# Fetching the mixing rows of the four chosen experts by indirect transfers instead of a transposed choice times a table

## The chip, the cores and the metric

One Trainium2 chip, one core. The metric is the device time of one execution in microseconds (us); lower is better. Engines are named as the profile names them: PE (TensorE), PEld (its weight loads), DVE (VectorE), ACT (ScalarE), POOL (GpSimd), SP (SyncE). An added q (POOLq, SPq) means the engine's own instruction queue, which also issues transfers.

## The reference

x has 4 batches of 512 tokens with 256 channels. After a layer norm, xn goes two ways, and both results are added to x:

```
# recurrence
gate = sigmoid(xn @ Wf.T); v = silu(xn @ Wi.T) * (1 - gate)
o = scan(o = gate * o + v over time)
rec = (o * rsqrt(mean(o*o) + eps) * gnorm_w * silu(xn @ Wg.T)) @ Wo
# mixture of experts: 128 experts, 4 chosen, 8 basis blocks of 128
topk_p, topk_idx = top_k(softmax(xt @ w_router), 4)
topk_w  = topk_p / (sum(topk_p) + 1e-8)
basis   = silu(xt @ w_gate) * (xt @ w_up)        # (T, 8, 128)
p = amplitudes[...,0]**2 + amplitudes[...,1]**2
mix = p / (sum(p) + 1e-8)                        # (128 experts, 8)
mixed = einsum(mix[topk_idx], basis); down = mixed @ w_down
out = sum_e(down * topk_w * expert_scale[topk_idx]) + shared expert
```

The last three lines are linear, so that each token needs only eight numbers: coef[t, k] = the sum over its four experts e of topk_w[e] * expert_scale[e] * mix[e, k]. With them mixed = sum_k coef[k] * basis[k] is formed once for each token and multiplied by w_down once. How coef is made is what the change is about.

## The kernel before

The batch is the outer loop (b = 0 to 3), NT = 4 tiles of 128 tokens the inner one. Every engine has its program written out by hand, in a fixed order, with semaphores between the engines; nothing is planned by a scheduler. An engine that waits holds up all that stands behind it in its program.

Products are made in three terms of a high and a low part (hi*hi, hi*lo, lo*hi). A batch goes in this order on PE: `recurrence` (six products for forget, input and output gate, two halves of the channels each), four products `shared` (gate and up of the shared expert, halves 0 and 1), then `unit(b, j, u)` for the four token tiles j and the two halves u of the routed width: 12 matmuls of 512 columns each that fill gate_ps[u] and up_ps[u]. Between the units stand `square_sums` (for the RMS norm), `mix_transpose(b, j)`, `project_channels` and `project_mixed`, the transposes of the next batch's xn, and, at the end, the next batch's `router`.

DVE multiplies act and up_ps into basis[u] (L576) and forms mixed[j] with eight multiply-adds by coef (L589, L592). ACT does the activations and the high parts, POOL the low parts of gated and sha (L292), the sum of squares (L319), the powers and the next batch's xn (`normalise`). At the start POOL also issues the transfers of the routed weights: rou_hi (L300), and rou_lo as an accumulation onto the negated high part (L303), so also down_hi and down_lo.

The choice of experts before the change: at the end of batch b, `find(b + 1)` takes the eight largest of 128 logits for each tile (L521), `mark(b + 1)` replaces the four largest by a mark (L529). In batch b + 1, ACT makes the exponentials (L366); DVE makes `chosen` = exponential where the mark stands (L553); PE transposes it (`chosen_transpose`, L806); ACT copies it to SBUF (`take_chosenT`, L387); PE multiplies it by the table mixw (`coef_sums`, L812); DVE divides (`coefs`, L561 to L571). The table mixw (128 experts x 8, and a ninth column of ones, for the sum) is made once by six small DVE instructions (L637 to L648). `mix(b, 0, 0)` is the first user of coef. On PE `coef_sums` stands in batch 0 just ahead of unit(0, 0, 0), and in later batches between shared(b, 1, 0) and shared(b, 0, 1), which itself waits for ACT's activation of the first gate half (L395). `square_sums` waits for coef_ready, as both use the PSUM buffer aux. `mix_transpose(b, 0)` comes behind a wait for `mean_square(b)` (L597), which stands on DVE behind mix(b, 0, 1).

Of the kernel before, what the change touches and what calls it, by code (L numbers as in the profile page):

```python
# [19 lines left out]
P = 128  # L20


def layer_kernel(nc, x, router_w, rec_w, shared_w, routed_w, down_w, gnorm, amps, escale, out):
# [12 lines left out]
    TOPK = 4  # L36
# [4 lines left out]
    LW = NE + NQ - TOPK  # L41
    PAD = -3.0e38
    MARK = 3.0e38
# [6 lines left out]
    with ctx:  # L50
# [30 lines left out]
        mixw = sb("mixw", [P, NK + 1])  # L81
# [13 lines left out]
        logits = sb("logits", [P, NT, LW])  # L95
        marked = sb("marked", [P, NT, LW])
        top8 = sb("top8", [P, NT, NQ])
        keys = sb("keys", [P, NT, NQ])
# [3 lines left out]
        chosen = sb("chosen", [P, NT, NE])  # L102
        chosenT = sb("chosenT", [P, T])
# [52 lines left out]
        consts_ready = sem("consts_ready")  # L156
# [22 lines left out]
        keys_ready = sem("keys_ready")  # L179
        negmax_ready = sem("negmax_ready")  # L180
        marked_ready = sem("marked_ready")
        exp_ready = sem("exp_ready")
        chosen_ready = sem("chosen_ready")
        chosenps_ready = sem("chosenps_ready")
        chosenT_ready = sem("chosenT_ready")
        coefps_ready = sem("coefps_ready")
# [53 lines left out]

        def rstd_at(b, k):
            return k if b == 0 else 2 + (b - 1) + k
# [14 lines left out]
        def _(sp):  # L257
# [5 lines left out]
            sp.dma_start(x_sb[1][:], x_v[1]).then_inc(x_loaded[1], 16)  # L263
            for b in range(NB):
# [10 lines left out]
        def _(pool):  # L275
# [36 lines left out]
            for w in range(2 * NU):  # L312
                pool.wait_ge(rouneg_ready, w + 1)
                rou_rest(w)
            pool.wait_ge(downneg_ready, 1)
            nc.gpsimd.dma_start(down_lo[:], down_w, accum_op=ALU.add).then_inc(downlo_loaded, 16)
            for b in range(NB):
                pool.wait_ge(state2_ready, b * DC + DC)
                nc.gpsimd.tensor_tensor(sumsq, state2[:, 0], state2[:, 1], ALU.add).then_inc(sumsq_ready, 1)  # L319
                for d in range(DC):  # L320
                    pool.wait_ge(gatedhi_ready, b * DC + d + 1)
                    low_part(gated_lo[:, d], gated[:, d], gated_hi[:, d], gatedlo_ready)
                for d in range(DC):
# [6 lines left out]
                if b < LAST:  # L330
                    normalise(b + 1)

        @block.scalar
        def _(sc):
# [20 lines left out]
            def take_logits(b):  # L355
                sc.wait_ge(router_ready, b + 1)
                nc.scalar.activation(logits[:, :, 0:NE], router_ps[b][:].rearrange("p (j e) -> p j e", j=NT),
# [6 lines left out]
            def exps(b, j):  # L364
                sc.wait_ge(negmax_ready, b + 1)
                nc.scalar.activation(expd[:, j], logits[:, j, 0:NE], ACT.Exp, bias=negmax[:, j:j + 1],  # L366
                                     accum_out=expsum[:, j:j + 1]).then_inc(exp_ready, 1)

# [15 lines left out]

            def take_chosenT(b):
                sc.wait_ge(chosenps_ready, b + 1)
                nc.scalar.activation(chosenT[:], aux[:], ACT.Copy).then_inc(chosenT_ready, 1)  # L387
# [23 lines left out]
            for b in range(NB):  # L411
                if b == 0:
# [14 lines left out]
                    for j in range(NT):  # L427
                        exps(0, j)
                    rou_negate(2)
# [8 lines left out]
                    take_chosenT(0)  # L438
# [4 lines left out]
                else:  # L443
                    for d in range(DC):
                        for j in range(d * HT, (d + 1) * HT):
                            exps(b, j)
                        forget(b, d)
                    for d in range(DC):
# [3 lines left out]
                    take_chosenT(b)  # L452
# [32 lines left out]
        def _(dve):  # L485
# [32 lines left out]
            def find(b):  # L518
                wait_apart(dve, logits_ready, b + 1)
                for j in range(NT):  # L520
                    nc.vector.max(top8[:, j], logits[:, j, 0:NE]).then_inc(top8_ready, 1)  # L521
                dve.wait_ge(top8_ready, b * NT + NT)
                nc.vector.tensor_scalar(negmax[:], top8[:, :, 0], -1.0, None, ALU.mult).then_inc(negmax_ready, 1)
                nc.vector.tensor_copy(keys[:, :, 0:TOPK], top8[:, :, 0:TOPK]).then_inc(keys_ready, 1)

            def mark(b):
                wait_apart(dve, keys_ready, b + 1)
                for j in range(NT):
                    nc.vector.match_replace(marked[:, j], keys[:, j], logits[:, j], MARK).then_inc(marked_ready, 1)  # L529
# [20 lines left out]
            def choose(b):  # L550
                dve.wait_ge(marked_ready, b * NT + NT)
                dve.wait_ge(exp_ready, b * NT + NT)
                nc.vector.scalar_tensor_tensor(chosen[:], marked[:, :, 0:NE], MARK, expd[:], ALU.is_equal,  # L553
# [432 lines left out]
```

## Time and profile before

| | us |
|---|---|
| median of 3 runs (212.87 to 212.96) | 212.9 |
| the profiled execution | 212.73 |
| its span, first to last instruction | 210.9 |
| PE busy | 204.7 (97%), 1127 matmuls |
| DVE busy | 146.0 (69%), 387 instructions |
| ACT busy | 91.4 (43%), 177 instructions |
| POOL busy | 57.9 (27%), 62 instructions |

Ends of matmuls are modelled, so that neighbouring ones overlap in the trace; the distance between two starts tells the pace. In the timelines a row gives the start in us from the span's start, the time covered, the engine, the line, the operation, output<-input, shapes and count, and in brackets how long the engine sat idle before it and what released it.

### The profile page before, as it was taken

To read this page: it belongs to the slowest core of one execution; us is meant where nothing else is said; L and a number is where in the kernel's file an instruction comes from. 1 tells how busy PE (TensorE), PEld (TensorE's weight loads), DVE (VectorE), ACT (ScalarE), POOL (GpSimd) and SP (SyncE) were. 2 spreads that over 40 slices of the span, in tenths; PEclk is the share of its full clock that TensorE was granted. 3 is DMA by queue.
4 is the path that set the end of the run, shared out by engine and by line. 5 is a ranking of instruction groups with operands and counts; after the bars stand their busy time and mean duration, and the time that the engine had idled before them with its cause. 6 is when DMAs were issued, how large, how long until landed. Compare 5 with 4: busy or idle time off the path is not lost.

```text
span 210.9 us, 3141 instructions
## 1 busy us (share of the span) xinstructions
PE 204.7 (97%) x1127; PEld 174.7 (83%) x1127; DVE 146.0 (69%) x387; ACT 91.4 (43%) x177; POOL 57.9 (27%) x62
## 2 busy tenths in 40 slices
PE   7999989999999999999999999999999999999994
PEld 7899778788897878888898778888899778888883
DVE  2777779779585937678677756687688563666764
ACT  2579973233249453116129654213417773221120
POOL 1631276660000083490000065192000038020000
PEclk9999999999999999999999999999999999999999
DMA  4999991000000200000001020000001000000001
GB/s 127 375 410 240 169 165 36 3 25 2 25 28 25 78 23 3 0 0 25 28 9 41 0 99 5 0 2 25 27 1 50 2 0 3 0 2 25 3 25 50
DMA packets 7040, 11.36 MB, mean 54 GB/s; under 512 B 1008, under 2 KB 5232, under 8 KB 7024
## 3 DMA queue, kind: packets, MB, share of 16 engines
q0 software_dynamic: 1440, 5.51, 10.9%
q1 hardware_dynamic: 5008, 5.51, 7.6%
q10 hardware_dynamic: 576, 0.14, 0.4%
q8 instruction: 9, 0.15, 0.3%
q14 instruction: 7, 0.06, 0.1%
HBM read 9.05 MB, written 2.10 MB: 53 GB/s over the span
## 4 chain that ended last, share of the span: by engine, by line
PE 72%; ACT 11%; DVE 9%; issue 3%; DMA 3%; SPq 1%; DVEq 0%
PE gate_ps L797 20%; PE up_ps L797 19%; PE proj L726 9%; PE wide L719 9%; DMA rec_st<-rec_w 3%; PE wide L742 3%; ACT L375 2%; DVE mixed L592 2%; PE up_ps L726 2%; PE aux L812 2%; DVE si L537 2%; DVE state L541 2%; ACT si L375 1%; PE wide L734 1%; ACT th L371 1%
## 5 line engine op out<-in xcount | busy, mean ns | idle before, releaser
L405 ACT ACTIVATE act<-gate_ps 128x512 f32<-128x512 f32 x32 | 19.1, 598 | 76.7 <-PE gate_ps L797 76.7
L592 DVE SCALAR_TENSOR_TENSOR mixed<-basis,coef,mixed 128x128 f32<-128x128 f32 x112 | 41.4, 370 | 4.0
L576 DVE TENSOR_TENSOR basis<-act,up_ps 128x512 f32<-128x512 f32 x32 | 22.0, 688 | 26.7 <-ACT act L405 26.7
L319 POOL TENSOR_TENSOR state<-state 128x512 f32<-128x512 f32 x4 | 5.1, 1276 | 86.1 <-ACT state L383 86.1
L797 PE MATMUL gate_ps<-rou_hi,xT_hi 128*128 128x512 f32 x64 | 26.6, 416 | 0.0
L797 PE MATMUL gate_ps<-rou_hi,xT_lo 128*128 128x512 f32 x64 | 25.3, 396 | 0.0
L797 PE MATMUL up_ps<-rou_hi,xT_hi 128*128 128x512 f32 x64 | 25.3, 395 | 0.0
L797 PE MATMUL up_ps<-rou_hi,xT_lo 128*128 128x512 f32 x64 | 25.2, 394 | 0.0
L797 PE MATMUL up_ps<-rou_lo,xT_hi 128*128 128x512 f32 x64 | 25.2, 394 | 0.0
L797 PE MATMUL gate_ps<-rou_lo,xT_hi 128*128 128x512 f32 x64 | 25.1, 392 | 0.0
L719 PE MATMUL wide<-xT_hi,rec_hi 128*128 128x512 f32 (+1 forms) x40 | 15.7, 391 | 0.0
L288 POOL TENSOR_SCALAR xn<-x_sb,mv,rstd 128x256 f32<-128x256 f32 x12 | 15.2, 1280 | 0.6 <-POOL rstd L285 0.6
L719 PE MATMUL wide<-xT_hi,rec_lo 128*128 128x512 f32 (+1 forms) x40 | 15.4, 384 | 0.0
L719 PE MATMUL wide<-xT_lo,rec_hi 128*128 128x512 f32 (+1 forms) x40 | 15.3, 383 | 0.0
L797 PEld LDWEIGHTS gate_ps<-rou_hi,xT_lo 128*128 128x128 f32 x64 | 12.1, 189 | 2.8
L797 PEld LDWEIGHTS up_ps<-rou_hi,xT_lo 128*128 128x128 f32 x64 | 12.0, 188 | 2.8
L797 PEld LDWEIGHTS up_ps<-rou_hi,xT_hi 128*128 128x128 f32 x64 | 12.0, 188 | 2.8
L797 PEld LDWEIGHTS up_ps<-rou_lo,xT_hi 128*128 128x128 f32 x64 | 12.0, 188 | 2.8
L797 PEld LDWEIGHTS gate_ps<-rou_hi,xT_hi 128*128 128x128 f32 x64 | 12.1, 189 | 2.6
L797 PEld LDWEIGHTS gate_ps<-rou_lo,xT_hi 128*128 128x128 f32 x64 | 12.1, 189 | 1.7
L719 PE MATMUL wide<-xT_hi,sha_hi 128*128 128x512 f32 x30 | 12.5, 415 | 0.5 <-ACT sha_act L395 0.5
L719 PE MATMUL wide<-xT_hi,sha_lo 128*128 128x512 f32 x30 | 11.8, 394 | 0.0
(185 smaller groups left out, 464.2 us busy)
## 6 DMA issues: line engine op xcount, KB each, us to landing
rou_hi<-routed_w POOLq DMA_DIRECT2D x4, 512.0 KB, 6.4
rou_lo<-routed_w POOLq DMA_DIRECT2D x4, 512.0 KB, 7.0
out<-out_sb SPq DMA_DIRECT2D x16, 128.0 KB, 1.7
x_sb<-x SPq DMA_DIRECT2D x3, 512.0 KB, 3.6
rec_st<-rec_w SPq DMA_DIRECT2D x3, 256.0 KB, 5.6
down_hi<-down_w POOLq DMA_DIRECT2D x1, 640.0 KB, 8.1
down_lo<-down_w POOLq DMA_DIRECT2D x1, 640.0 KB, 6.2
x_sb<-x SPq DMA_DIRECT2D x2, 256.0 KB, 3.9
```

The source lines that it names most:

```text
L288: nc.gpsimd.tensor_scalar(xn[:, j], x_sb[b % 2][:, j], mv[:, j, 0:1], rstd[:, j:j + 1], ALU.subtract, ALU.mult).then_inc(xn_ready, 1)
L319: nc.gpsimd.tensor_tensor(sumsq, state2[:, 0], state2[:, 1], ALU.add).then_inc(sumsq_ready, 1)
L375: nc.scalar.activation(si[:, d], input_ps[b][d][:], ACT.Silu).then_inc(si_ready, 1)
L405: nc.scalar.activation(act[u][:], gate_ps[u][:], ACT.Silu).then_inc(act_ready[u], 1)
L537: nc.vector.scalar_tensor_tensor(inflow[:, d], th[:, d], -1.0, si[:, d], ALU.add, ALU.mult).then_inc(inflow_ready, 1)
L541: nc.vector.tensor_tensor_scan(state[:, d], decay[:, d], inflow[:, d], 0.0, ALU.mult, ALU.add).then_inc(state_ready, 1)
L576: nc.vector.tensor_tensor(basis[u][:], act[u][:], up_ps[u][:], ALU.mult).then_inc(basis_ready[u], 1)
L592: nc.vector.scalar_tensor_tensor(m[:], basis[u][:, k * P:(k + 1) * P], c, m[:], ALU.mult, ALU.add).then_inc(mix_steps, 1)
L719: last = nc.tensor.matmul(ps, a, c, start=(n == 0), stop=(n == len(terms) - 1))
L726: last = nc.tensor.matmul(ps, a, c, start=(start and n == 0), stop=(stop and n == len(terms) - 1))
L742: last = nc.tensor.matmul(router_ps[b][:, j * NE:(j + 1) * NE], xT[:, k, j * P:(j + 1) * P], router_sb[:, k], start=(k == 0), stop=(k == K ...
L797: last = nc.tensor.matmul(ps[:], part[:, k, s], r[:, w, k], start=(k == 0 and n == 0 and r is rou_hi), stop=(k == KC - 1 and n == 1 and r ...
```

## The change

The table, now 128 x 8, is stored once into a DRAM tensor by SP. `mark` becomes `rank`: DVE finds the positions of the eight largest logits (`max_index`), and the differences of the four largest to the largest; ACT exponentiates those (`top_exps`), and DVE makes the four shares of a token from them (`shares`). POOL fetches, for each token tile and each of the four ranks, the 128 table rows (32 bytes each) that the positions name: 16 indirect transfers a batch (`pick`). DVE's `coefs` multiplies rows and shares and sums over the four. `chosen_transpose`, `coef_sums`, `take_chosenT` and `choose` go. In batch 0 the picks stand between POOL's other work, tile by tile; in later batches all 16 stand behind `normalise(b + 1)` and ahead of that batch's sum of squares. `coefs` waits for the picks of its tiles: in batch 0 for tile 0 alone, and for tiles 1 to 3 behind mix(0, 0, 1), ahead of mean_square(0); in later batches for all four, between shared_mul(b, 0) and shared_mul(b, 1).

```diff
@@ SP
             sp.dma_start(x_sb[1][:], x_v[1]).then_inc(x_loaded[1], 16)
+            sp.wait_ge(mixw_steps, 6)
+            sp.dma_start(table, mixw[:]).then_inc(table_stored, 16)
@@ POOL
+            def pick(b, j):
+                pool.wait_ge(rank_ready, b * NT + j + 1)
+                for e in range(TOPK):
+                    nc.gpsimd.indirect_dma_start(picked[:, j, e], None, table,
+                                                 bass.IndirectOffsetOnAxis(rank8[:, j, e:e + 1], 0)).then_inc(picked_loaded[j], 16)
...
             nc.gpsimd.dma_start(down_hi[:], down_w).then_inc(downhi_loaded, 16)
-            for w in range(2 * NU):
+            for w in range(2):
                 pool.wait_ge(rouneg_ready, w + 1)
                 rou_rest(w)
+            pool.wait_ge(table_stored, 16)
+            pick(0, 0)
+            for w in range(2, 2 * NU):
+                pool.wait_ge(rouneg_ready, w + 1)
+                rou_rest(w)
+            pick(0, 1)
             pool.wait_ge(downneg_ready, 1)
             nc.gpsimd.dma_start(down_lo[:], down_w, accum_op=ALU.add).then_inc(downlo_loaded, 16)
             for b in range(NB):
+                if b == 0:
+                    pick(0, 2)
                 pool.wait_ge(state2_ready, b * DC + DC)
                 nc.gpsimd.tensor_tensor(sumsq, state2[:, 0], state2[:, 1], ALU.add).then_inc(sumsq_ready, 1)
                 for d in range(DC):
                     pool.wait_ge(gatedhi_ready, b * DC + d + 1)
                     low_part(gated_lo[:, d], gated[:, d], gated_hi[:, d], gatedlo_ready)
+                if b == 0:
+                    pick(0, 3)
...
                 if b < LAST:
                     normalise(b + 1)
+                    for j in range(NT):
+                        pick(b + 1, j)
@@ ACT (top_exps behind the exps and forgets, ahead of inputs; in batch 0 ahead of rou_negate(2))
+            def top_exps(b):
+                sc.wait_ge(shifted_ready, b + 1)
+                nc.scalar.activation(topexp[:], shifted[:], ACT.Exp).then_inc(topexp_ready, 1)
-                    take_chosenT(b)
@@ DVE
-            def mark(b):
-                    nc.vector.match_replace(marked[:, j], keys[:, j], logits[:, j], MARK).then_inc(marked_ready, 1)
+            def rank(b):
+                for j in range(NT):
+                    nc.vector.max_index(rank8[:, j], top8[:, j], logits[:, j]).then_inc(rank_ready, 1)
+                nc.vector.tensor_tensor(shifted[:], top8[:, :, 0:TOPK], top8[:, :, 0:1].to_broadcast([P, NT, TOPK]),
+                                        ALU.subtract).then_inc(shifted_ready, 1)
-            def choose(b):
...
+            def shares(b):
+                dve.wait_ge(topexp_ready, b + 1)
+                nc.vector.reduce_sum(topsum[:], topexp[:], axis=AX.X).then_inc(topsum_ready, 1)
...
+                nc.vector.scalar_tensor_tensor(den[:], expsum[:], FFN_EPS, topsum[:], ALU.mult, ALU.add).then_inc(den_ready, 1)
...
+                nc.vector.reciprocal(deninv[:], den[:]).then_inc(deninv_ready, 1)
...
+                nc.vector.tensor_tensor(share[:], topexp[:], deninv[:].rearrange("p (j o) -> p j o", o=1).to_broadcast([P, NT, TOPK]),
+                                        ALU.mult).then_inc(share_ready, 1)
+            def coefs(b, js, k):
+                for j in range(js.start, js.stop):
+                    dve.wait_ge(picked_loaded[j], 16 * TOPK * (b + 1))
+                dve.wait_ge(share_ready, b + 1)
...
+                nc.vector.tensor_tensor(
+                    weighed[:, js].rearrange("p j e k -> p (j e) k"), picked[:, js].rearrange("p j e k -> p (j e) k"),
+                    share[:, js].rearrange("p j (e o) -> p (j e) o", o=1).to_broadcast([P, n * TOPK, NK]),
+                    ALU.mult).then_inc(weighed_ready, 1)
+                dve.wait_ge(weighed_ready, coefs_at(b, k))
+                nc.vector.reduce_sum(coef[:, js], weighed[:, js].rearrange("p j e k -> p j k e"), axis=AX.X).then_inc(coef_ready, 1)
@@ DVE order, batch 0
-                    coefs(0)
+                    coefs(0, slice(0, 1), 1)
...
                 mix(b, 0, 0)
                 mix(b, 0, 1)
+                if b == 0:
+                    coefs(0, slice(1, NT), 2)
                 mean_square(b)
@@ DVE order, later batches (choose(b) becomes shares(b))
                     shared_mul(b, 0)
-                    coefs(b)
+                    coefs(b, slice(0, NT), 1)
                     shared_mul(b, 1)
@@ PE
-            def chosen_transpose(b):
-            def coef_sums(b):
...
             def square_sums(b):
-                pe.wait_ge(coef_ready, b + 1)
+                if b == 0:
+                    pe.wait_ge(ones_ready, 1)
+                pe.wait_ge(logits_ready, b + 1)
                 pe.wait_ge(sumsq_ready, b + 1)
```

## Rows read from the trace of the kernel before

**Rows 1.** The page: busy time (share) xinstructions; granted clock in 40 slices.
```profile
PE 204.7 (97%) x1127; PEld 174.7 (83%) x1127; DVE 146.0 (69%) x387; ACT 91.4 (43%) x177; POOL 57.9 (27%) x62
PEclk9999999999999999999999999999999999999999
```

**Rows 2.** Stretch of batch 1: PE, PEld, DVE, ACT, POOL busy, clock, DMA share, GB/s.
```profile
62.40:111.60 49.20, 49.06 (x266) 41.48 (x265) 34.72 (x94) 21.02 (x43) 13.67 (x12) 1.00 0.07 22
```

**Rows 3.** Timeline of PE, batch 1.
```profile
74.38 1.06 PE L812 MATMUL aux<-mixw,chosenT 128*128 128x9 f32 x8
75.38 0.50 PE L719 MATMUL wide<-xT_hi,sha_hi 128*128 128x512 f32 x1
...
84.66 0.48 PE L797 MATMUL gate_ps<-rou_hi,xT_hi 128*128 128x512 f32 x1
...
87.54 0.27 PE L825 MATMUL aux<-ident,mixed 128*128 128x128 f32 x1
```

**Rows 4.** Timeline of ACT, batch 1.
```profile
66.02 1.28 ACT L375 ACT_TABLE_LOAD   x1
...
73.75 0.58 ACT L387 ACTIVATE chosenT<-aux 128x512 f32<-128x512 f32 x1
...
74.74 0.59 ACT L395 ACTIVATE sha_act<-wide 128x512 f32<-128x512 f32 x1
```

**Rows 5.** Timeline of DVE, batch 1.
```profile
63.40 0.28 DVE L529 MATCH_REPLACE8 marked<-keys,logits 128x132 f32<-128x132 f32 x1
...
69.88 0.67 DVE L553 SCALAR_TENSOR_TENSOR chosen<-marked,expd 128x512 f32<-128x512 f32 x1
...
78.46 0.69 DVE L559 TENSOR_TENSOR sha_act<-sha_act,wide 128x512 f32<-128x512 f32 x1 [1.84 <-PE wide L719]
...
81.49 0.69 DVE L576 TENSOR_TENSOR basis<-act,up_ps 128x512 f32<-128x512 f32 x1 [0.27 <-ACT act L405]
...
84.29 0.69 DVE L576 TENSOR_TENSOR basis<-act,up_ps 128x512 f32<-128x512 f32 x1 [0.62 <-ACT act L405]
...
86.44 0.15 DVE L597 TENSOR_SCALAR meansq<-aux 128x4 f32<-128x4 f32 x1
```

**Rows 6.** Timeline of PE, batch 0.
```profile
27.69 1.03 PE L812 MATMUL aux<-mixw,chosenT 128*128 128x9 f32 x8 [0.56 <-ACT chosenT L387]
28.58 0.48 PE L797 MATMUL gate_ps<-rou_hi,xT_hi 128*128 128x512 f32 x1
...
38.17 0.31 PE L825 MATMUL aux<-ident,mixed 128*128 128x128 f32 x1
```

**Rows 7.** Groups by line, POOL: busy us, mean ns of one, idle before.
```profile
L327 POOL TENSOR_TENSOR rpow<-meansq,neghalf 128x4 f32<-128x4 f32 x4 | 4.1, 1032 | 19.7 <-DVE meansq L597 19.7
L303 POOL DMA_DIRECT2D rou_lo<-routed_w x4 | 3.5, 865 | 8.0 <-ACT rou_lo L353 7.9
L329 POOL TENSOR_SCALAR rscale<-rpow 128x4 f32<-128x4 f32 x4 | 0.8, 195 | 0.8 <-POOL rpow L327 0.8
L311 POOL DMA_DIRECT2D down_hi<-down_w x1 | 0.5, 547 | 0.0
```

**Rows 8.** Transfers: issuing queue, count, KB each, median us from issue to landing.
```profile
out<-out_sb SPq DMA_DIRECT2D x16, 128.0 KB, 1.7
amps_sb<-amps ACTq DMA_DIRECT2D x1, 8.0 KB, 2.3
gnorm_sb<-gnorm ACTq DMA_DIRECT2D x1, 1.0 KB, 4.8
```

**Rows 9.** Timeline of DVE, the last of the table's steps.
```profile
13.67 0.29 DVE L648 TENSOR_SCALAR mixw<-power,escaled,escale_sb 128x8 f32<-128x8 f32 x1
```

**Rows 10.** Timeline of POOL, batch 0.
```profile
14.72 1.80 POOL L303 DMA_DIRECT2D rou_lo<-routed_w  x2 [3.52 <-ACT rou_lo L353]
...
28.66 1.30 POOL L319 TENSOR_TENSOR state<-state 128x512 f32<-128x512 f32 x1 [0.47 <-ACT state L383]
29.93 2.55 POOL L292 TENSOR_TENSOR gated_lo<-decay,gated_hi 128x512 fp32r<-128x512 f32 x2
```

More of the change, by code:

```diff
@@ L80, in layer_kernel @@
         escaled = sb("escaled", [P, 1])
-        mixw = sb("mixw", [P, NK + 1])
+        mixw = sb("mixw", [P, NK])
+        table = nc.dram_tensor("mix_table", [NE, NK], fp32, kind="Internal").ap()
         ones = sb("ones", [P, 1])
@@ L94, in layer_kernel @@
         xT = sb("xT", [P, KC, T])
-        logits = sb("logits", [P, NT, LW])
-        marked = sb("marked", [P, NT, LW])
+        logits = sb("logits", [P, NT, NE])
         top8 = sb("top8", [P, NT, NQ])
-        keys = sb("keys", [P, NT, NQ])
+        rank8 = sb("rank8", [P, NT, NQ], mybir.dt.uint32)
+        shifted = sb("shifted", [P, NT, TOPK])
+        topexp = sb("topexp", [P, NT, TOPK])
+        topsum = sb("topsum", [P, NT])
+        share = sb("share", [P, NT, TOPK])
+        picked = sb("picked", [P, NT, TOPK, NK])
+        weighed = sb("weighed", [P, NT, TOPK, NK])
         negmax = sb("negmax", [P, NT])
@@ L178, in layer_kernel @@
         top8_ready = sem("top8_ready")
-        keys_ready = sem("keys_ready")
+        rank_ready = sem("rank_ready")
+        picked_loaded = [sem(f"picked_loaded{j}") for j in range(NT)]
+        shifted_ready = sem("shifted_ready")
+        topexp_ready = sem("topexp_ready")
+        topsum_ready = sem("topsum_ready")
+        share_ready = sem("share_ready")
+        weighed_ready = sem("weighed_ready")
         negmax_ready = sem("negmax_ready")
-        marked_ready = sem("marked_ready")
         exp_ready = sem("exp_ready")
[L183 to L186, printed above, removed]
         den_ready = sem("den_ready")
@@ L428, in _ @@
                         exps(0, j)
+                    top_exps(0)
                     rou_negate(2)
@@ L447, in _ @@
                         forget(b, d)
+                    top_exps(b)
                     for d in range(DC):
@@ L652, in _ @@
             find(0)
-            mark(0)
+            rank(0)
             dve.wait_ge(small_loaded[2], 16)
@@ L659, in _ @@
                 if b == 0:
-                    choose(0)
+                    shares(0)
                     stats(1)
@@ L671, in _ @@
                     recur(b, 0)
-                    choose(b)
+                    shares(b)
                     gate(b, 0)
@@ L709, in _ @@
                     finish(b, 3)
-                    mark(b + 1)
+                    rank(b + 1)
                 else:
@@ L801, in unit @@
                                 last.then_inc(ready, 1)
-            def chosen_transpose(b):
-                pe.wait_ge(chosen_ready, b + 1)
-                for j in range(NT):
-                    last = nc.tensor.transpose(aux[:, j * P:(j + 1) * P], chosen[:, j], ident[:])
-                last.then_inc(chosenps_ready, 1)
-            def coef_sums(b):
-                pe.wait_ge(chosenT_ready, b + 1)
-                for j in range(NT):
-                    last = nc.tensor.matmul(aux[:, j * 16:j * 16 + NK + 1], chosenT[:, j * P:(j + 1) * P], mixw[:],
-                                            start=True, stop=True)
-                last.then_inc(coefps_ready, 1)
             def square_sums(b):
-                pe.wait_ge(coef_ready, b + 1)
+                if b == 0:
+                    pe.wait_ge(ones_ready, 1)
+                pe.wait_ge(logits_ready, b + 1)
                 pe.wait_ge(sumsq_ready, b + 1)
@@ L913, in _ @@
                     shared(b, 1, 0)
-                    coef_sums(b)
                     pe.wait_ge(shaact_ready, b * DC + 1)
```

53 lines of the change are left out of this document (14 added, 39 removed).

## The prediction

> **What bounds the kernel now.** I read the page's busy times first. PE is busy 97% of the span, and its granted clock is full in all 40 slices [rows 1]. The reader is to see there that almost nothing but PE work can be taken away with profit, and that every wait put in front of PE costs its full length. The stretch of one middle batch says the same: 49.06 of 49.20 us on PE, 34.7 on DVE, 21.0 on ACT and 13.7 on POOL [rows 2]. POOL looks free, with 35 us of idle time a batch; the question is whether they lie where the change needs them.
>
> Then I followed in the timelines the two places where coef stands in the way, one for later batches [rows 3 to 5] and one for batch 0 [rows 6, 9, 10].
>
> **What goes.** PE loses 4 transposes and 8 small matmuls a batch. In batch 0, coef_sums with the wait for chosenT ahead of it takes PE from about 27.1 (27.69 less 0.56) to 28.58, so some 1.4 us [rows 6]. In batch 1 the eight matmuls fill 74.38 to 75.38, 1.0 us. But the next product, at 75.38, may not start before ACT has ended sha_act, and that runs from 74.74 to 75.33 [rows 3, 4]. So what stands behind the removed work is an ACT chain that is just as late. It gets 0.5 us shorter by take_chosenT (0.58 of busy time, a slot of 0.47), and longer by top_exps ahead of the table load (66.02) that starts this chain: 0.2 us, estimated from the 0.2 of POOL's and DVE's tiny instructions [rows 4, 7]. DVE's choose (0.6) becomes four small instructions in shares, each 0.15 to 0.2: another 0.2 on the same chain [rows 5]. That leaves 0.1 us a later batch. The whole gain is 1.4 + 3 x 0.1 = 1.7 us, and only if nothing new is late.
>
> **What is added, and where it queues.** DVE's max_index I put at a slot of match_replace (0.28 with its value load ahead), so rank costs what mark did. The two new instructions in coefs are put at 0.25 us each, between the 0.15 of the smallest and the 0.67 of a 512-column one; 0.5 us [rows 5].
>
> The large item is POOL: 16 indirect transfers a batch, 64 in all, one behind the other. Let p be POOL's time for one pick. The trace holds no indirect transfer. From below: POOL's plain transfer of 128 rows, 0.55 us. Nearest: its accumulating one, 0.87 us, for as many rows. From above nothing in the trace bounds it well: POOL's slowest four-column instruction takes 1.03 us [rows 7], and one pick could take that and a transfer's 0.87 together, 1.9 us. A pick makes descriptors for 128 rows, as the accumulating transfer does (0.87), reads 128 positions out of SBUF (one tiny POOL instruction, 0.2), and computes 128 addresses, for which I add 0.1 by judgement. I take p = 1.15 us, and keep 0.55 and 1.9 as ends. From the end of an issue to the landing I take 1.7 us: 128 KB stores take 1.7, the 8 KB load 2.3 with its issue in it [rows 8].
>
> *Later batches, in the times of batch 1.* The first position is ready where the first match_replace ended, 63.68, or 63.6 without the copy of the keys [rows 5]. The 16 picks end at 63.6 + 16p and land 1.7 later. coefs waits for them on DVE, and behind it stand: coefs itself 0.5; shared_mul(1, 1) and the statistics of the next batch (78.46 to 81.49 less 0.27 idle, 2.76); basis and mixing of half 0 (81.49 to 84.29 less 0.62 idle, 2.18); those of half 1 (84.29 to 86.44, 2.15); meansq 0.15. The sum is 7.74 [rows 5]. PE needs meansq and mixed[0] for the transpose that it now starts at 87.54 [rows 3]. PE's stall there is
>
> 63.6 + 16p + 1.7 + 7.74 + 0.05 - 87.54 = 16p - 14.45 us.
>
> At p = 1.15 that is 3.95 us, in batch 1 and again in batch 2. The other users of that DVE work are less late: unit(1, 1, 0) at 84.66 [rows 3] needs only the first basis, 4.0 behind the landing. POOL's own work behind the picks is covered too: the sum of squares would end at 63.6 + 18.4 + 1.3 = 83.3, just ahead of square_sums, that ends at 84.66. Batch 3 has no statistics: the chain there goes over coefs 0.5, shared_mul 0.69 [rows 5], its high part and act on ACT, 0.6 each [rows 4], then basis and mixing as above (2.17 and 2.17) and meansq 0.15: about 6.9, so 16p - 15.3, or 3.1 us. The three make 11.0 us. All these waits go away below p = 0.9.
>
> *Batch 0.* POOL's program is a chain without much idle time then. It starts when the table has landed: made at 13.96 [rows 9], issued by SP (idle then) in 0.4, and landing after 4 us rather than 1.7, as small transfers took up to 4.8 in the loading stage [rows 8]; that is 18.4, where the first position is ready too. From there: 4 picks; two rou_lo issues 1.80; 4 picks; down_lo 0.85; 4 picks; sum of squares 1.30; gated_lo 2.55 [rows 10]; 4 picks; landing 1.7; then on DVE coefs 0.6 and meansq 0.15. All but the picks is 18.4 + 1.80 + 0.85 + 1.30 + 2.55 + 1.7 + 0.6 + 0.15 + 0.05 = 27.4. PE transposes mixed[0] at 38.17 [rows 6]. The stall is 27.4 + 16p - 38.2 = 16p - 10.8, at p = 1.15 7.6 us. What is late on the way, the last rou_lo by 3 us for unit(0, 0, 1) and the sum of squares by some 5, lies inside this stall, as does the 1.4 us that PE gained.
>
> *The clock.* A PE that sits idle for 4 to 7 us may be granted the half clock (1.2 GHz) when it comes back. The profile shows full clock throughout [rows 1], so it has no price; by bounds it is nothing, or one unit (12 matmuls in 2.8 us) at half pace, 2.8 us more after each long stall. I take the middle, 1.4 us, for the three stalls of about 4 us and more: 4.2 us.
>
> **The sum.** Stalls 7.6 + 11.0 = 18.6, clock 4.2: 22.8 us on the profiled 212.73, so 235.5; the median stood 0.17 above the profiled execution, so 235.7, and I say 235.5.
>
> **Against pages.** Of the picks' price: the POOL rows of direct transfers show 0.55 to 0.87 us of engine time each [rows 7], with several under way at once. The Trainium skill, DMA: Bandwidth & Descriptors, section "Anatomy of one DMA — SWDGE (gpsimd) path", says that making descriptors is a small part of a transfer's fixed 2 us or so, and that the wait for the written data to be confirmed is most of it. By that the picks would cost little each and overlap; that is the first rival below.
>
> **Rivals.**
>
> Cheap picks, ending on the other side. If making 128 descriptors costs POOL the same for an indirect transfer as for the plain one (p = 0.55), the last landing of batch 0 lets PE's transpose go at 27.4 + 8.8 = 36.2, before it is needed, and later batches are 5.6 us early. PE then keeps what it was relieved of, 1.7 us: 211.2. It decides at p = 0.6: PE is ready 1.4 us earlier, at 36.8. For it speaks the row of down_hi; against it that accumulating transfers already cost 0.87, and a list of positions has to be read besides.
>
> Middling picks, p from 0.7 to 0.95: batch 0 alone stalls, or nearly so. At 0.87, the accumulating row as it stands, 3.1 us there and none later, 216.
>
> DVE holds POOL up. While the picks of a later batch are made, DVE is more than half busy, mostly with instructions with two inputs from SBUF. If a pick must wait for the end of the one that runs (0.7 to 1.2 us each), p comes near 1.7 us: 16.4 + 2 x 12.8 + 11.9 = 53.9, with the clock 58, so 271. Against it: the sum of squares and gated_lo on POOL took 1.27 to 1.30 each, beside whatever DVE did [rows 10]. For such a lock stands the Trainium skill, SBUF — State Buffer, section "SBUF: two separate sides": the two engines share a port pair, held for a whole instruction, and descriptors written by GpSimd wait for it. By that rule picks would cost as in this rival.
>
> The clock does not fall: 231.3, or it falls for a whole unit each time: 239.9. This is within the forecast.
>
> **Chances.** The forecast (p from 0.95 to 1.45, so 219 to 255 with its clock term) 0.62; middling picks 0.17; cheap picks that end faster 0.05; about even, where the stall in batch 0 just eats the gain, 0.03; picks beyond 1.45 us 0.13. The range of 8 in 10 is 216 to 262: it reaches over most of the middling case and into the dear one. Faster by over 0.2% 0.05, within 0.2% (what this kernel's measurement can tell) 0.03, slower 0.92.
>
> **What would show it.** In the changed kernel's timeline of POOL: 64 indirect transfers, in runs of 16 from just behind rank, each about 1.15 us. In DVE's waits: the multiplication in coefs, released by transfers into picked, idle for some 8 us in batch 0 and 5 to 7 in the others. On PE: four gaps ahead of the transpose of mixed[0] (7.6, 4, 4, 3 us), and granted clock under full in slices behind them. The gaps that followed chosenT and the 12 small instructions gone, without gain. I am wrong if picks run at under 0.9 us, if they are made twice as slowly beside DVE, if the landing and not the issue is long, or if a wait for the sum of squares shows up first.

## The result and the profile after

The changed kernel takes 262.9 us (262.7 to 263.3), the one before 212.9: a ratio of 1.235 [1.233, 1.237]. Forecast were 235.5 us and a range of 216 to 262. The direction was right, but the result lies 0.9 us beyond the range, and the loss of 50 us is more than twice the 22.8 foreseen. The profiled span grew from 210.9 to 261.1.

The page of the changed kernel, busy time and slices, is the counterpart of [rows 1]:

```profile
PE 215.0 (82%) x1079; PEld 178.3 (68%) x1079; DVE 159.0 (61%) x394; ACT 89.4 (34%) x177; POOL 124.9 (48%) x126
...
PE   7798648499999892399999995199999988269995
...
PEclk9999995779999999579999998559999999558999
```

PE has 48 instructions fewer and more busy time. Four troughs stand in its row, one a batch, and behind each the granted clock falls from full to half, which [rows 1] never showed.

The chain that ended last, by engine and then by line, and the group of the picks:

```profile
PE 44%; POOL 27%; DVE 12%; issue 9%; DMA 6%; ACT 1%; SPq 1%; DVEq 0%
POOL picked L310 24%; PE gate_ps L828 15%; PE up_ps L828 14%; PE proj L757 8%; DVE weighed L598 4%; DMA picked<-mix_table,rank 4%; DMA rec_st<-rec_w 2%; PE wide L773 2%; DVE top L547 1%; DVE basis L608 1%; DVE rank L553 1%; DVE bn L514 1%; PE wide L765 1%; POOL gated_lo L300 1%; PE aux L845 1%
...
L310 POOL DMA_INDIRECT picked<-mix_table,rank x64 | 67.4, 1052 | 80.2 <-DVE rank L553 62.0
```

POOL was idle over two thirds of a batch in [rows 2], and now carries a quarter of the path. Here are the picks in POOL's timeline of batch 1, the counterpart of the prices in [rows 7]:

```profile
78.50 1.06 POOL L310 DMA_INDIRECT picked<-mix_table,rank  x1 [20.51 <-DVE rank L553]
79.87 0.98 POOL L310 DMA_INDIRECT picked<-mix_table,rank  x1 [0.30 <-issue]
81.16 0.94 POOL L310 DMA_INDIRECT picked<-mix_table,rank  x1 [0.30 <-issue]
82.41 0.94 POOL L310 DMA_INDIRECT picked<-mix_table,rank  x1 [0.30 <-issue]
83.65 1.78 POOL L310 DMA_INDIRECT picked<-mix_table,rank  x1 [0.30 <-issue]
85.73 1.10 POOL L310 DMA_INDIRECT picked<-mix_table,rank  x1 [0.30 <-issue]
87.14 1.56 POOL L310 DMA_INDIRECT picked<-mix_table,rank  x1 [0.30 <-issue]
...
98.99 0.94 POOL L310 DMA_INDIRECT picked<-mix_table,rank  x1 [0.30 <-issue]
99.95 1.28 POOL L341 TENSOR_TENSOR state<-state 128x512 f32<-128x512 f32 x1
101.17 2.49 POOL L300 TENSOR_TENSOR gated_lo<-decay,gated_hi 128x512 fp32r<-128x512 f32 x2
103.61 1.26 POOL L300 TENSOR_TENSOR sha_l<-sha_act,sha_h 128x512 fp32r<-128x512 f32 x1
```

The undisturbed pick takes 0.94 us and a gap of 0.30 that no other engine ends: 1.25 from start to start. Four of the 16 take more than 1 us, two of them 1.78 and 1.56. From 78.50 to 99.93 it is 21.4 us, 1.34 each.

And DVE's timeline of the same stretch, the counterpart of [rows 5]:

```profile
83.45 1.23 DVE L567 TENSOR_TENSOR_SCAN state<-decay,si 128x512 f32<-128x512 f32 x1
...
86.73 1.23 DVE L567 TENSOR_TENSOR_SCAN state<-decay,si 128x512 f32<-128x512 f32 x1
...
101.57 3.46 DVE L598 TENSOR_TENSOR weighed<-picked,share 128x128 f32<-128x128 f32 x1 [11.16 <-DMA picked<-mix_table,rank]
105.06 0.38 DVE L603 TENSOR_REDUCE coef<-weighed 128x32 f32<-128x128 f32 x1
```

The wait for the rows is there, 11.2 us, and then something that the forecast did not have: a multiplication of 128 x 128 elements takes 3.46 us. It starts while POOL is in gated_lo and ends at 105.03, just behind the end of sha_l (104.87).

What PE waited for, summed over the four batches (us in total, times, the longest):

```profile
PE gate_ps L828 <- DVE basis L608: 17.1, 3, 6.4
PE aux L840 <- POOL state L341: 13.1, 4, 4.0
PE aux L845 <- DVE meansq L629: 3.9, 1, 3.9
```

The first is unit(b, 1, 0) of the later batches, the second square_sums, the third the transpose of mixed[0] in batch 0.

How much each batch lost can be read from one mark, DVE's first `find` of the next batch (the maxima over the logits). Before it stood at 61.95, 111.20 and 160.44; now, in DVE's timeline:

```profile
76.55 0.86 DVE L547 MAX8 top<-logits 128x8 f32<-128x128 f32 x4
137.66 0.87 DVE L547 MAX8 top<-logits 128x8 f32<-128x128 f32 x4
198.99 0.87 DVE L547 MAX8 top<-logits 128x8 f32<-128x128 f32 x4
```

Batch 0 lost 14.6 us, batch 1 11.9 (61.1 instead of 49.25), batch 2 12.1, batch 3 with the end 11.65 (62.1 instead of 50.5). The sum is 50.2, all of the difference.

### The profile page after: what moved, and what is told of

The parts are those of the page before. It is cut to its first block, busy times and chain, and to the rows that moved or that the text cites. A ratio compares the mean times of both kernels' runs of the same rounds, so it can differ in the third digit from the quotient of the medians.

```text
span 261.1 us, 3123 instructions
## 1 busy us (share of the span) xinstructions
PE 215.0 (82%) x1079; PEld 178.3 (68%) x1079; DVE 159.0 (61%) x394; ACT 89.4 (34%) x177; POOL 124.9 (48%) x126
## 4 chain that ended last, share of the span: by engine, by line
PE 44%; POOL 27%; DVE 12%; issue 9%; DMA 6%; ACT 1%; SPq 1%; DVEq 0%
POOL picked L310 24%; PE gate_ps L828 15%; PE up_ps L828 14%; PE proj L757 8%; DVE weighed L598 4%; DMA picked<-mix_table,rank 4%; DMA rec_st<-rec_w 2%; PE wide L773 2%; DVE top L547 1%; DVE basis L608 1%; DVE rank L553 1%; DVE bn L514 1%; PE wide L765 1%; POOL gated_lo L300 1%; PE aux L845 1%
## 5 line engine op out<-in xcount | busy, mean ns | idle before, releaser
L310 POOL DMA_INDIRECT picked<-mix_table,rank x64 | 67.4, 1052 | 80.2 <-DVE rank L553 62.0
L624 DVE SCALAR_TENSOR_TENSOR mixed<-basis,coef,mixed 128x128 f32<-128x128 f32 x112 | 44.2, 395 | 4.0
L828 PE MATMUL gate_ps<-rou_hi,xT_hi 128*128 128x512 f32 x64 | 29.4, 460 | 19.7 <-DVE basis L608 17.1
L598 DVE TENSOR_TENSOR weighed<-picked,share 128x128 f32<-128x128 f32 (+2 forms) x5 | 11.8, 2357 | 39.6 <-DMA picked<-mix_table,rank 39.6
L828 PE MATMUL gate_ps<-rou_hi,xT_lo 128*128 128x512 f32 x64 | 27.7, 433 | 0.0
L828 PE MATMUL up_ps<-rou_hi,xT_lo 128*128 128x512 f32 x64 | 27.7, 433 | 0.0
L828 PE MATMUL gate_ps<-rou_lo,xT_hi 128*128 128x512 f32 x64 | 27.5, 430 | 0.0
L828 PE MATMUL up_ps<-rou_hi,xT_hi 128*128 128x512 f32 x64 | 27.4, 428 | 0.0
L425 ACT ACTIVATE sha_h<-sha_act 128x512 fp32r<-128x512 f32 x8 | 4.9, 625 | 40.9 <-DVE sha_act L579 40.9
L840 PE MATMUL aux<-ones,state 128*128 128x1 f32 x32 | 6.5, 326 | 13.1 <-POOL state L341 13.1
L840 PEld LDWEIGHTS aux<-ones,state 128*128 128x128 f32 x32 | 6.3, 294 | 14.7 <-issue 14.7
```

The source lines that it names most:

```text
L310: nc.gpsimd.indirect_dma_start(picked[:, j, e], None, table, bass.IndirectOffsetOnAxis(rank8[:, j, e:e + 1], 0)).then_inc(picked_loaded[j] ...
L425: nc.scalar.activation(sha_h[:, d], sha[:, d], ACT.Copy).then_inc(shah_ready, 1)
L598: nc.vector.tensor_tensor(weighed[:, js].rearrange("p j e k -> p (j e) k"), picked[:, js].rearrange("p j e k -> p (j e) k"), share[:, js]. ...
L624: nc.vector.scalar_tensor_tensor(m[:], basis[u][:, k * P:(k + 1) * P], c, m[:], ALU.mult, ALU.add).then_inc(mix_steps, 1)
L828: last = nc.tensor.matmul(ps[:], part[:, k, s], r[:, w, k], start=(k == 0 and n == 0 and r is rou_hi), stop=(k == KC - 1 and n == 1 and r ...
L840: last = nc.tensor.matmul(aux[:, j:j + 1], sumsq[:, j * P:(j + 1) * P], ones[:], start=True, stop=True)
```

## The experiments

The theory after this reading had three parts: the picks cost POOL 1.25 to 1.35 us each, whatever they carry, and the queue makes them late; DVE's instructions stand still beside a run of large POOL instructions; and every long PE stall is followed by half clock. The rival for the first part is the number of rows or the latency, for the second a multiplication that is slow by its broadcast operand, for the third that the chain behind a stall is not PE's.

### What a pick's price is made of

**plain_picks**
```diff
-nc.gpsimd.indirect_dma_start(picked[:, j, e], None, table, IndirectOffsetOnAxis(rank8[:, j, e:e+1], 0))
+nc.gpsimd.dma_start(picked[:, j, e], table)
```


> Each pick is a plain transfer of the whole 128 x 8 table to the same place, issued by POOL with the same waits; the rows are not those of the chosen experts. Theory (the indirection costs, not the 128 small rows): POOL needs 0.55 to 0.65 us for each and leaves no gap of 0.3, batch 0 stalls at most 1 us, later ones not at all: 212 to 214 us. Rival (128 descriptors of 32 bytes cost what they cost, whatever their source): 1.25 us each and 263.

Measured: 219.3 us, 1.030 [1.027, 1.033]. The group of the picks, from the page of this kernel:

```profile
L310 POOL DMA_DIRECT2D picked<-mix_table x64 | 36.5, 644 | 60.0 <-DVE rank L552 60.0
```

The shortest and the median are 0.54 and 0.55 us, back to back. So the indirection costs 0.7 us of the 1.25 (this kernel fetches the table as it lies, and not the rows of the chosen experts). The later batches are 49.1 us apart, with no stall left, as expected. Batch 0 still lost 6.6 us, which the expectation did not have. Its cause stands in DVE's and POOL's timelines of batch 0:

```profile
31.37 7.95 DVE L620 TENSOR_SCALAR mixed<-basis,coef 128x128 f32<-128x128 f32 x1
```
```profile
30.50 1.66 POOL L340 TENSOR_TENSOR state<-state 128x512 f32<-128x512 f32 x1
31.76 2.88 POOL L300 TENSOR_TENSOR gated_lo<-decay,gated_hi 128x512 fp32r<-128x512 f32 x2
34.22 2.49 POOL L310 DMA_DIRECT2D picked<-mix_table  x4
36.39 2.84 POOL L300 TENSOR_TENSOR sha_l<-sha_act,sha_h 128x512 fp32r<-128x512 f32 x2
```

A DVE instruction that takes 0.29 elsewhere took 7.95 us: it starts inside the sum of squares and ends at 39.32, when POOL has run out of work (39.23). The four plain transfers inside the run leave no gap, and it does not get through. Plain transfers alone do not hold DVE up: in batch 1, two scans beside the row of 16 take their usual 1.22 to 1.23 us.

**half_rows**
```diff
+nc.vector.memset(picked[:], 0.0)
...
-nc.gpsimd.indirect_dma_start(picked[:, j, e], None, table, ...(rank8[:, j, e:e+1], 0))
+nc.gpsimd.indirect_dma_start(picked[0:64, j, e], None, table, ...(rank8[0:64, j, e:e+1], 0))
```


> Each pick fetches rows for partitions 0 to 63 alone; the rest of the rows is zero. Theory (POOL's 0.94 us goes with the rows, the 0.30 us gap with the instruction): about 0.5 + 0.3 = 0.8 us a pick; batch 0 stalls by 2 us, later batches not: 214 to 216 us. Rival (a pick costs the same for any number of rows): 1.25 us a pick, 262 us.

Measured: 255.1 us (a single execution). Half the rows take 0.90 us instead of 0.94, with the same gap. The theory of this run fell: the price belongs to the instruction, not to its rows. That 8 us came back all the same has another source besides. In batch 1 the 16 picks take 19.85 us instead of 21.43; the rows are 0.6 of that, and 0.9 is one long pick that is gone: the fifth starts almost together with DVE's first scan and takes 0.90 instead of 1.78 (see below, rivals).

**two_ranks**
```diff
-for e in range(TOPK):
+for e in range(2):
...                                  # coefs waits for these and sums over two ranks
```


> Only the two best experts of each token are fetched and summed, 8 picks a batch in place of 16; coef is not the reference's. Theory (each pick takes POOL 1.25 us, whatever is in it): in later batches the rows land 10 us earlier, no stall is left there and the distance between two batches is 49.2 us again; batch 0 ends 1 to 3 us late: 213 to 217 us. Rival (the picks' latency or their landing in the weights' traffic is what counts): more than half of the 50 us stays.

Measured: 220.4 us (a single execution). Half the instructions take 42 of the 50 us away, where half the rows took 8. The distance of later batches is 49.7 and 50.0. It missed its range by 3 us on batch 0 (6.6 us late), for the reason found above: one instruction of mix(0, 0, 0) took 3.93 us and one of mix(0, 0, 1) 3.15.

### The two places where lateness enters

**rows_at_hand**
```diff
-    for j in range(js.start, js.stop): dve.wait_ge(picked_loaded[j], ...)
-    nc.vector.tensor_tensor(weighed[:, js], picked[:, js], share...)
+    nc.vector.tensor_tensor(weighed[:, js], rows_const[:, js], share...)
...
+    for j in range(NT): dve.wait_ge(picked_loaded[j], ...)     # at the batch's end
```


> All 64 picks are issued as in the changed kernel, but coefs multiplies a constant SBUF tile in place of the picked rows (so coef is not the reference's) and does not wait for them; DVE waits for their landing only at the end of each batch. Theory (the loss has two halves, the wait for the rows on DVE and the picks' place in POOL's queue ahead of the sum of squares): only the second half is left. Batch 0: the sum of squares still ends near 40, PE some 6 us late; later batches: sum of squares ends 2.5 to 3 us after PE wants it. With little clock loss about 228 us. Rival 1 (only the landing matters): 213. Rival 2 (POOL's queue is the whole of it, the landing wait is hidden behind it): near 263.

Measured: 241.3 us, 1.133 [1.129, 1.138]. Between the theory's 228 and the rival's 263: without any wait for the rows ahead of coefs more than half of the loss remains. The later batches are 54.6 us apart, 5.4 over [rows 2]'s stretch. DVE's timeline of batch 1:

```profile
96.72 7.84 DVE L623 SCALAR_TENSOR_TENSOR mixed<-basis,coef,mixed 128x128 f32<-128x128 f32 x4
104.47 0.15 DVE L628 TENSOR_SCALAR meansq<-aux 128x4 f32<-128x4 f32 x1
```

Four steps that took 1.5 us in the kernel before take 7.8. One of the four alone takes 6.68. They meet POOL's run of sum of squares, gated_lo and sha_l (97.45 to 103.62), which the picks pushed to where DVE mixes. I had counted the 3.1 us that PE waits for the sum of squares, and not this.

### DVE beside POOL

**weigh_apart**
```diff
+if b > 0: pool.wait_ge(weighed_ready, coefs_at(b, 1))      # ahead of the sum of squares
+if b == 0: pool.wait_ge(weighed_ready, 2)                  # behind pick(0, 3)
```


> The changed kernel, but POOL starts its sum of squares (later batches) and its low parts of sha (batch 0) only when DVE's multiplication of rows and shares is done. Theory (that multiplication took 3.5 us because DVE stood still while POOL ran its three large two-input instructions back to back): it falls to about 0.25 us, 3 us less in each of three batches, nearly 1 in batch 0, so 253 us. Rival (the multiplication is slow by itself, through its broadcast operand): it stays at 3.5 us and the time at 263 or a little over, as POOL now waits.

Measured: 254.7 us, 1.196 [1.193, 1.200]. The multiplication of batch 1, which waits as before for the rows:

```profile
100.80 0.29 DVE L601 TENSOR_TENSOR weighed<-picked,share 128x128 f32<-128x128 f32 x1 [11.05 <-DMA picked<-mix_table,rank]
```

From 3.46 to 0.29, with the same operands: the instruction itself is not slow. 8.2 us came back, less than the expected 10. PE waits 4.9 us instead of 3.0 for the later sum of squares, but in batch 1 it waits another 1.2 us for DVE's basis behind it, so this costs nothing there. What was lost again is on DVE: other small instructions now meet POOL's run, in batch 1 the last one of the statistics with 0.95 us instead of 0.17 and the first mixing step with 0.66 instead of 0.29.

**pause_in_run**
```diff
                 for d in range(DC): ... low_part(gated_lo ...)
+                if b > 0: pool.wait_ge(weighed_ready, coefs_at(b, 1))
                 for d in range(DC): ... low_part(sha_l ...)
```


> The changed kernel, but in later batches POOL starts its two low parts of sha only when DVE's multiplication of rows and shares is done; sum of squares and the low parts of gated stay where they are, right behind the picks. Theory (DVE's instruction stands still as long as POOL goes from one large instruction to the next without a break, and gets through at the first break): the multiplication ends with gated_lo, 2.1 to 2.3 us after its start instead of 3.5, and the time falls by 3 x 1.2 us, to 259. Rival (it gets its turn between two POOL instructions, or is slow by itself): no change, 263.

Measured: 257.9 us, 1.212 [1.208, 1.215].

```profile
100.81 2.35 DVE L600 TENSOR_TENSOR weighed<-picked,share 128x128 f32<-128x128 f32 x1 [11.04 <-DMA picked<-mix_table,rank]
```

It ends at the first break that POOL makes, behind gated_lo, as the theory had it (2.1 to 2.3 us). So here DVE's instruction waits for the end of the run of POOL instructions, and not for the end of the one that it met.

It is not always so. In the trace of tile_by_tile (below), the multiplication for tile 0 of batch 1 meets the first of two gated_lo instructions, which ends at 88.48, and it ends at 88.54, though the second one follows without a gap:

```profile
87.19 2.54 POOL L300 TENSOR_TENSOR gated_lo<-decay,gated_hi 128x512 fp32r<-128x512 f32 x2
87.56 0.98 DVE L600 TENSOR_TENSOR weighed<-picked,share 128x32 f32<-128x32 f32 x1
```

No run shows what decides between the two cases.

### The clock

**kept_busy**
```diff
+                pe.wait_ge(sha_ready, b * DC + 1)
...
+                fill(32 if b == 0 else 22)                     # transposes of ident into proj
                 square_sums(b)
+                fill(0 if b == 0 else 46 if b < LAST else 34)
                 unit(b, 1, 0)
+                fill(30 if b == 0 else 0)
                 pe.wait_ge(meansq_ready, b + 1)
```


> The changed kernel with extra transposes of the identity into the idle PSUM buffer proj where PE stands still: 32 and 30 in batch 0, 22 and 46 in later batches (34 in the last), 0.12 us each. Theory (each stall is followed by some 5 us at half clock that cost 2.3 to 2.7 us of PE work): granted clock 1.00 nearly all through, 4 x 2.4 us less, about 253 us. Rival (the chain behind the stall is DVE's, the clock costs nothing): 263 or slightly more.

Measured: 257.5 us, 1.209 [1.206, 1.212], mean granted clock 0.987 instead of 0.901. What half clock costs in the changed kernel is seen in its windows (columns as in [rows 2]):

```profile
98.00:103.00 5.00, 1.38 (x10) 0.97 (x8) 1.43 (x1) 0.00 (x0) 4.68 (x5) 1.00 0.04 2
103.00:108.00 5.00, 0.00 (x0) 0.00 (x0) 4.79 (x13) 1.60 (x3) 3.09 (x3) 0.54 0.00 0
108.00:113.00 5.00, 4.18 (x10) 3.34 (x11) 4.09 (x12) 0.00 (x0) 0.58 (x2) 0.50 0.00 0
113.00:118.00 5.00, 5.00 (x27) 4.17 (x27) 3.17 (x8) 1.47 (x3) 4.58 (x6) 0.94 0.01 3
```

PE did little from 98 and nothing from 103; the clock falls to 0.50, and the ten matmuls after 108 run at half pace. With the fill, 5.4 us come back, 1.3 a batch. Half clock costs PE more than that by itself (the expectation had 2.4), but part of it lay beside DVE's mixing, which was late as well: in batch 1 of the changed kernel DVE's meansq was done at 112.37, and PE, after its slow unit, transposed mixed[0] at 113.89.

### Where the picks can lie

**tile_by_tile**
```diff
 # order on POOL, batch b: rank | pick 0, 1 | sumsq, gated_lo, sha_l | pick 2 | rpow, rscale, xn(b+1) | pick 3
+if b > 0: pick(b, 2)          # ahead of meansq (b == 0: behind rscale)
...
+pick(b, 3)                    # behind normalise(b + 1), then pick(b + 1, 0), pick(b + 1, 1)
...
 # DVE
+coefs(b, slice(j, j + 1), j + 1)   ahead of each mix(b, j, 0)
```


> The same picks, other places: on POOL tiles 0 and 1 behind rank, then the sum of squares and the low parts, tile 2, the powers and the next xn, tile 3 (batch 0: tile 2 just ahead of normalise(1), tile 3 behind it); on DVE coefs works tile by tile just ahead of mix(b, j, 0). Theory (POOL has the time, 13.7 of 49 us busy and 21.4 us of picks; only the order made it late): later batches do not stall; batch 0 stalls for the transposes of xn(1), which come 5 to 7 us later. 218 to 221 us. Rival (POOL and DVE get in each other's way wherever the picks lie, or the four multiplications ahead of each mix stand still behind POOL): later batches still lose 2 us or more each, 226 and over.

Measured: 223.8 us, 1.049 [1.044, 1.054]. The later batches are 49.2 us apart: all 16 picks are hidden. What is left is batch 0, 11.8 us late. The range was missed by 3 us there: the stand-still of DVE is in it again (one mixing step of 7.9 us), and the granted clock falls to 0.5 in one slice and below full in two more.

**tile_by_tile_act**, with the same and on ACT, later batches:
```diff
-inputs, outgate, square for d = 0, 1; gated_high(b, 0); shared_act(b, 0); gated_high(b, 1); shared_act(b, 1)
+inputs, outgate, square for d = 0; inputs, outgate for d = 1; shared_act(b, 0); square(b, 1);
+gated_high(b, 0); gated_high(b, 1); shared_act(b, 1)
```


> As tile_by_tile, and on ACT in later batches the activation of the shared expert's first gate half goes ahead of the second square and of the high part of gated. Theory (with coef_sums gone PE waits there for that activation, which stands behind the scan of the second half): the gain that PE was relieved of, 1.4 us a batch, comes out in three batches: 4 us under tile_by_tile. Rival (another wait is as late): 1 us under it or the same.

Measured: 220.6 us, 1.037 [1.034, 1.040]. The distance falls from 49.2 to 48.2: PE's idle time ahead of that product was indeed ACT's doing, but the gain is 1.0 a batch and not 1.4 (the time fell by 3.3 us, 4 expected).

**before_act** and **before_act_again**: the kernel before with take_chosenT and shared_act(b, 0) moved the same way.

> The kernel before, with the same new place for that ACT activation and for take_chosenT, both ahead of the second square. Theory: PE still does its 12 small instructions, but no longer waits for chosenT in later batches: 0.3 to 0.5 us a batch, 211.5 to 212.0 us. Rival (the wait for chosenT was already covered): 212.9.

> The kernel before with the other ACT order, as in before_act, here on the same chip as first_as_before to compare them: 211.3 us.

Measured: 0.993 both times, [0.990, 0.995] and [0.991, 0.995], 211.3 and 211.4 us. 48.7 us between batches: the new order on ACT gives 0.5 a batch with the table product still there. So of the 1.0 above, 0.5 is the order's alone, and 0.5 comes from the product that went.

**first_as_before**: tile_by_tile_act, with batch 0 as in the kernel before (marks, transposes, table product), and no picks in it.

> tile_by_tile_act for batches 1 to 3, and batch 0 with the marks, transposes and table product on PE as in the kernel before. Theory (in batch 0 POOL's queue is full and no order hides the picks; in later batches they are hidden and PE is relieved): the 11 us of batch 0 go, the later batches keep their 48.2 us: 209.5 us, under before_act by about 1.5. Rival (the picks for batch 1, or DVE's extra small instructions, bring back what PE was spared): 211 or more.

Measured: 213.9 us, 1.004 [1.002, 1.006]. Batch 0 is repaired (its mark at 61.94, as before), but the later batches are 50.2 and 49.9 us apart, and the expected 209.5 was missed by 4.4. DVE's timeline of batch 1 says why:

```profile
74.96 5.50 DVE L640 TENSOR_TENSOR weighed<-picked,share 128x32 f32<-128x32 f32 x1
```

The multiplication for tile 0 stands from just before POOL's run (75.36) to its end (80.40).

**first_before_apart**
```diff
+if b > 0: pool.wait_ge(weighed_ready, (b - 1) * NT + 1)     # ahead of the sum of squares
```


> first_as_before, and POOL starts the sum of squares of a later batch only when DVE's multiplication for tile 0 is done. Its rows landed 3 us earlier, so POOL loses nothing. Theory (first_as_before lost what PE was spared because that multiplication of 128 x 32 took 5.5 us, standing from its start until the end of POOL's run of large instructions): it falls to 0.2 us, the distance between batches from 50.0 to 48.2 us, the time to 209.5 us, under before_act's 211.3. Rival (the picks cost DVE or PE something else as well): 211 or more.

Measured: 210.25 us, 0.987 [0.985, 0.989].

```profile
75.18 0.18 DVE L642 TENSOR_TENSOR weighed<-picked,share 128x32 f32<-128x32 f32 x1
...
62.15 0.86 DVE L566 MAX8 top<-logits 128x8 f32<-128x128 f32 x4
110.35 0.86 DVE L566 MAX8 top<-logits 128x8 f32<-128x128 f32 x4
158.55 0.87 DVE L566 MAX8 top<-logits 128x8 f32<-128x128 f32 x4
```

48.2 us between batches. This version is 1.3% faster than the kernel before and 0.6% faster than that kernel with the better ACT order, each measured against the kernel before on its own chip; the intervals touch neither each other nor one. So in the later batches the table product can go to indirect picks with profit, if they lie where POOL is free and their user on DVE does not meet POOL's large instructions. Its expectation of 209.5 was 0.75 too low.

## Why the prediction was right or wrong

Right: the way of the change; PE as the bound whose waits cost their full length; that the work taken off PE gives nothing back by itself, since ACT's activation is as late (tile_by_tile is at 49.2 us a batch, and only moving that activation gave 1.0); that the rows are released late by POOL's queue and not by their latency (1.6 us from the last issue's end to the multiplication, 1.7 forecast); the chain from there over DVE; and about the clock's share, 5.4 us measured by the fill and 4.2 forecast. That one is luck in part: 1.4 us was the middle between two bounds, for three stalls, and it came out as 1.0 to 1.8 in each of four (1.0 in batch 0, 1.3, 1.3 and 1.8).

The first step that failed is the term p, the time of one pick. I put it at 1.15 us, of 0.87 for descriptors, 0.2 for reading and 0.1 for addresses. It measured 0.94 + 0.30, with some longer: 21.4 us for 16 picks against 18.4 in a later batch, and 21.2 in batch 0. That is 3 us in each batch, 12 in all. The breakdown was wrong too: half the rows change the price by 0.04 us, and plain_picks puts 0.7 us on the indirection, for which I had 0.3.

The second is the 0.5 us of coefs. In later batches it took 3.8 (101.57 to 105.36), 3.3 more; in batch 0 1.4 instead of 0.6. weigh_apart shows that taking the meeting with POOL away gives 8.2 us back. Behind it lies a step that reasoned the wrong way round. As evidence against the rival in which DVE holds POOL up I read that POOL's instructions keep their time beside DVE's [rows 10]. I did not ask what DVE's do beside POOL's. The trace of before had it: the first instruction of mix(0, 0, 0), 0.29 us in its other 15 places, took 1.20 there, beside sha_l, and ended at 33.81, just behind the first of the two sha_l instructions (33.73).

```profile
32.44 2.53 POOL L292 TENSOR_TENSOR sha_l<-sha_act,sha_h 128x512 fp32r<-128x512 f32 x2
32.61 1.20 DVE L589 TENSOR_SCALAR mixed<-basis,coef 128x128 f32<-128x128 f32 x1
```

For batch 1 the two terms make 6.3 of the 6.5 us that were missing (11.9 against 5.35). In batch 0, 12.1 us of stall against 7.6 are 2.8 of picks, 0.8 of coefs and 0.9 of a later start (19.31 instead of 18.4). In batch 3 I had also left the clock out, where PE stood still for 3.0 and 4.9 us, and slices at half clock followed. Of the 27.4 us between the forecast loss and the measured one, about 12 are the picks, 11 coefs and 1 the later start; the other 4 are this clock and differences that no run separates.

The order of what is late was wrong as well: I named the transpose of mixed[0] as first. My own numbers had the first basis 4.0 us behind the landing at 83.7, so at 87.7, which is 3.0 later than unit(1, 1, 0) wants it; the gap belonged ahead of that unit. And that a wait for the sum of squares shows up first was one of my signs of being wrong. In later batches PE stood still first for the sum of squares (3.0 us), then for the first basis ahead of unit(b, 1, 0) (6.4, 5.8 and 4.9 us). DVE reaches the first basis ahead of the transpose, and half clock made the unit between them long enough to cover the rest.

Of the rivals, the one in which DVE holds POOL up (1.7 us a pick) is partly real: in the changed kernel the two longest picks of a batch, 1.78 and 1.56 us, lie over the two scans on DVE (83.45 and 86.73), 1.5 us a later batch. No run took the scans away, but tile_by_tile moved the picks against them. There the fifth pick starts 0.03 us behind the start of the scan instead of 0.20, and keeps its 0.95, while the scan takes 1.28 instead of 1.23:

```profile
80.61 1.28 DVE L569 TENSOR_TENSOR_SCAN state<-decay,si 128x512 f32<-128x512 f32 x1
80.64 0.95 POOL L310 DMA_INDIRECT picked<-mix_table,rank  x1 [0.30 <-issue]
```

In first_as_before, a pick that starts 0.06 us behind the scan (119.09 and 119.03) takes 1.93. So it is the scan that began first, by little, that lengthens a pick, and most picks of a batch meet none.

The Trainium skill, SBUF — State Buffer, section "SBUF: two separate sides", has the two engines exclude each other through a shared port pair, whichever starts first holding it for the whole instruction (on DVE's side this goes for instructions in a two-port mode or with two inputs from SBUF). Of this, weigh_apart and pause_in_run agree that POOL's large instructions keep DVE's out, and the 1.20 us above and the 0.98 us of tile_by_tile span one POOL instruction each. But the 3.46 us and the 7.95 us span several, and there the measurement decides. The cheap rival fell: picks cost 1.25 us and do not overlap on POOL. The rule behind it, from the Trainium skill, DMA: Bandwidth & Descriptors, section "Anatomy of one DMA — SWDGE (gpsimd) path", that making descriptors is small, holds for the half of the rows (0.04 us), while the instruction's own 0.9 us is not small.

What stays open: what the 0.30 us gap behind each indirect transfer is (the profile names no engine), and why DVE is let in between two instructions of POOL's run in some places and not in others. The picks as such do not shut it out: a mixing step of 0.35 us in batch 0 of the changed kernel (36.98 to 37.33) lies wholly inside a pick (36.40 to 37.34).

## What to carry to other kernels

A queue that is idle for two thirds of the time can still be late: count how many instructions of fixed price are put in line between a result and its first user, and place them where the engine is free, not only where the data is ready. When work moves onto POOL, look for DVE instructions that will now lie beside POOL's long runs, and make one of the two wait for the other where that costs nothing. Work taken off the bounding engine brings its time only when the next wait there is moved too.

## What the runs showed of the hardware that I had not expected

- An indirect transfer of 32-byte rows costs POOL 0.94 us for 128 rows and 0.90 for 64, and 0.30 us of gap; a plain transfer to the same place 0.54 us and no gap.
- A small DVE instruction on SBUF operands can stand still for as long as POOL goes from one large instruction to the next without a break: 3.46, 5.50 and 7.95 us instead of 0.29, 0.18 and 0.29. Four plain transfers inside a run did not let it in; a wait on POOL did. In other places it got in behind the first POOL instruction, after 1.20 and 0.98 us.
- An indirect transfer's issue takes 1.78 us instead of 0.94 when it starts 0.20 us behind the start of a scan on DVE, and 0.95 when it starts 0.03 behind it.
- In batch 1 PE stood still for 3.0 us and, after eight one-column matmuls, for another 6.4; the granted clock was then 0.50 for the next ten matmuls. Keeping PE busy in the stalls with transposes that nobody reads brought 5.4 us back.
